# V products in quads over four column groups, and attention denominators split between GpSimd and ScalarE

### Which function is being tuned?

```python
H, E, L, S = 16, 32, 512, 8192
q = (Q @ Wq + bq).reshape(B, L, H, E)
k = (K @ Wk + bk).reshape(B, S, H, E)
v = (V @ Wv + bv).reshape(B, S, H, E)
scores = jnp.einsum('blhe,bshe->bhls', q, k)
A = jax.nn.softmax(scores / np.sqrt(E), axis=-1)
out = jnp.einsum('bhls,bshd->blhd', A, v).reshape(B, L, H * E)
return out @ We + be
```

### What does the change do?

V products: four key tiles instead of three are multiplied at a time, one in each of the four groups of 32 columns, and no products with ones are made for key tiles. The attention's cycle becomes four pairs, eight maximum tiles and the V products of eight key tiles; a head has eight cycles, and the last two quads of V products of a head are issued in the first cycle of the next. `prob` has eight pairs of slots instead of six.

Denominators: the keys' chunks 0, 3, 6, 9, 12 and 15 (2, 4, ..., 12 for the first head) are summed from the maximum pass: once VectorE has the maximum of such a tile, ScalarE takes the exponential of the same PSUM tile against that maximum, with an accumulated sum per query (`part`); the bank of the ring comes free after that. When the head's maximum is known, ScalarE computes the factor that brings each partial sum to it, VectorE multiplies and adds, and four transposing matmuls put the result beside the other sums. The other ten chunks' pairs are added on GpSimd, 19 additions a head instead of 20.

Around it: queries are stored negated, so that the maximum becomes a minimum and the exponential has scale -1; the copies of outputs and of sums from PSUM move from ScalarE to VectorE; the first eight maximum tiles of a head are computed one head earlier; in the projections, ScalarE makes the partial sums of the first head (24 tiles).

```diff
-CYCLE = 3
-CYCLES = -(-KEYT // (2 * CYCLE))
-MAX_ITEMS = (7, 7, 7, 7, 7, 6, 6, 6, 6, 5, 0)
+PAIRS = KEYT // 2
+QUADS = KEYT // 4
+CYCLE = 4
+CYCLES = PAIRS // CYCLE
+PER_CYCLE = 8
 SUM_CYCLE = 3
-PASS1 = [("max", k // TT, k % TT) for k in range(NCH * TT)]
+NEG_CYCLE = CYCLES - 2
+AHEAD = PER_CYCLE
+SUMMED = tuple(range(0, NCH, 3))
+SUMMED_FIRST = tuple(range(2, NCH - 2, 2))
+NSUM = len(SUMMED)
+def summed(h):
+    return SUMMED_FIRST if isinstance(h, int) and h == 0 else SUMMED
+def pool_pairs(h):
+    return [p for p in range(PAIRS) if p * 2 * P // CH not in summed(h)]
+POOL_ADDS = len(pool_pairs(0)) - 1
+def pool_adds(h, p):
+    pairs = pool_pairs(h)
+    return max(1, pairs.index(p)) if p in pairs else 0
+def mixed(tiles):
+    with_sum, without = [e for e in tiles if e[0] in SUMMED], [e for e in tiles if e[0] not in SUMMED]
+    out, half = [], len(tiles) // 2
+    for n in range(len(tiles)):
+        due = ((n + 1) * NSUM * TT + half) // len(tiles) > (n * NSUM * TT + half) // len(tiles)
+        out.append(with_sum.pop(0) if due else without.pop(0))
+    return out
+PASS1 = mixed([(k // TT, k % TT) for k in range(NCH * TT)])
...
+SLOTS = 8
...
+    first, one_more, two_more = h == 0, h < H - 1, h < H - 2
+    left = [("max", 1, c, t) for c, t in PASS1[AHEAD:]] if one_more else []
+    left += [("max", 2, c, t) for c, t in PASS1[:AHEAD]] if two_more else []
+    out, place = [], 0
     for c in range(CYCLES):
-        start = sum(MAX_ITEMS[:c])
-        mine = [] if last else [("item", number(k)) + PASS1[k] for k in range(start, start + MAX_ITEMS[c])]
-        pairs = [("st", p) for p in range(c * CYCLE, min(PAIRS, (c + 1) * CYCLE))]
-        cuts = [mine[0:1], mine[1:3], mine[3:5], mine[5:]]
-        for n, pair in enumerate(pairs):
-            out += cuts[n] + [pair]
-        for cut in cuts[len(pairs):]:
-            out += cut
+        mine, left = left[:PER_CYCLE], left[PER_CYCLE:]
+        for n in range(CYCLE):
+            share = PER_CYCLE // CYCLE
+            out += [("item",) + kind for kind in mine[n * share:(n + 1) * share]] + [("st", c * CYCLE + n)]
         if c == SUM_CYCLE and not first:
-            out.append(("item", SUM, "sum", 0, 0))
-        if c > 0:
-            out += [("pv", 2 * (c - 1)), ("pv", 2 * (c - 1) + 1)]
-    if not last:
-        out.append(("item", ITEMS - 1, "neg", 0, 0))
-    return out + [("pv", r) for r in range(2 * (CYCLES - 1), TRIPLES)]
-def ring_at(h, k):
-    banks, bank = len(RING), k % len(RING)
+            out.append(("item", "sum", 0, 0, 0))
+        if c > 0 or not first:
+            back, block = (0, c - 1) if c > 0 else (1, CYCLES - 1)
+            out += [("pv", back, 2 * block), ("pv", back, 2 * block + 1)]
+        if c == NEG_CYCLE and one_more:
+            out.append(("item", "neg", 1, 0, 0))
...
+                    if sums:
+                        for t in range(TT):
+                            eng.wait_ge(first_low, 4 * (i - 2) + t + 1)
+                            eng.activation(unread[:, :], psum[:, FIRST, :], ACT.Exp, scale=-1.0,
+                                           bias=mx[:, t, :][:, bass.ds(c - 2, 1)],
+                                           accum_out=part[:, 0, t, :][:, bass.ds(i - 2, 1)]).then_inc(first_taken, 1)
...
+                    for k, p in enumerate(pool_pairs(h)):
+                        if k == 0:
+                            continue
                         if k == 1 and use_over:
-                            taken(eng, ring_at(h - 1, SUM))
-                        eng.wait_ge(exp_done, h * PAIRS + (3 * k + 2) // 2 + 1)
-                        tiles = [(3 * n + 1 + SLOTS * u) % (2 * SLOTS) for n in (0, k)]
-                        pair = prob[:, tiles[1]:tiles[1] + 2, :]
+                            taken(eng, ring_of(h - 1, "sum"))
+                        eng.wait_ge(exp_done, h * PAIRS + p + 1)
...
-                def copy_out(h):
-                    eng.wait_ge(pv_done, TRIPLES * (h + 1))
-                    eng.activation(osb[:, :], psum[:, OUT, :], ACT.Copy).then_inc(sums_out, 1)
-                def take_sum(h, u, stores):
-                    at = ring_at(h, SUM)
-                    eng.wait_ge(ring_ready, at[0] + 1)
-                    wait(eng, s_attst[1 - u], 64 * stores)
-                    eng.activation(att[1 - u][:, :], psum[:, RING[at[2]], :], ACT.Copy)\
-                       .then_inc(ring_free[at[2]], 1)
-                def step(h, u, stores, first=False):
-                    if not first:
-                        copy_out(h - 1)
-                    for p in range(PAIRS):
+                def sum_tile(e, i, u):
+                    _, place, _, heads, kc, qt = e
+                    h = i * 2 + u
+                    at = ring_at(h, place)
+                    eng.wait_ge(low_ready, len(WITH_SUM) * (h + heads - 1) + WITH_SUM.index((kc, qt)) + 1)
+                    to = part[:, (u + heads) % 2, qt, SUMMED.index(kc):SUMMED.index(kc) + 1]
+                    eng.activation(unread[at[2]][:, :], psum[:, RING[at[2]], :], ACT.Exp, scale=-1.0,
+                                   bias=mx[:, qt, kc:kc + 1], accum_out=to).then_inc(ring_free[at[2]], 1)
+                def factors(h):
+                    eng.wait_ge(beyond_ready, h + 1)
+                    eng.activation(factor[:, :, :], beyond[:, :, :], ACT.Exp).then_inc(factor_ready, 1)
+                def from_ring(entries, i, u):
+                    for e in entries:
+                        if e[2] == "neg":
+                            factors(i * 2 + u + 1)
+                        elif e[2] == "max" and e[4:] in WITH_SUM and not (e[3] == 1 and isinstance(i, int) and i < 0):
+                            sum_tile(e, i, u)
+                def step(i, u):
+                    h = i * 2 + u
+                    earlier = []
+                    for e in schedule(h if isinstance(h, int) else MIDDLE):
+                        if e[0] == "item":
+                            earlier.append(e)
+                        if e[0] != "st":
+                            continue
+                        p = e[1]
                         eng.wait_ge(st_ready, h * PAIRS + p + 1)
-                        back, q = slot_before(u, p)
-                        wait(eng, pv_done, (h * TRIPLES - (TRIPLES if back > p else 0)) + triples_through(q))
-                        if not (first and back > p):
-                            eng.wait_ge(pool_added, (h * POOL_ADDS - (POOL_ADDS if back > p else 0)) + pool_adds(q))
-                        at, b = 2 * slot_of(u, p), p % 2
-                        eng.activation(prob[:, at:at + 2, :], psum[:, 2 * b:2 * b + 2, :], ACT.Exp)\
+                        before = (h, p - SLOTS) if p >= SLOTS else (h - 1, p - SLOTS + PAIRS)
+                        if not (isinstance(h, int) and before[0] < 0):
+                            eng.wait_ge(pv_done, before[0] * QUADS + before[1] // 2 + 1)
+                            adds = pool_adds(*before)
+                            if adds:
+                                eng.wait_ge(pool_added, before[0] * POOL_ADDS + adds)
+                        at, b = 2 * (p % SLOTS), p % 2
+                        eng.activation(prob[:, at:at + 2, :], psum[:, 2 * b:2 * b + 2, :], ACT.Exp, scale=-1.0)\
                            .then_inc(exp_done, 1)
-                        if p == CYCLE * (SUM_CYCLE + 1) - 1 and not first:
-                            take_sum(h, u, stores)
-                step(0, 0, 0, first=True)
-                step(1, 1, 0)
-                step(2, 0, 0)
-                step(3, 1, 1)
-                with eng.Fori(2, H // 2 - 1) as i:
-                    step(i * 2, 0, i - 1)
-                    step(i * 2 + 1, 1, i)
-                step(H - 2, 0, H // 2 - 2)
-                step(H - 1, 1, H // 2 - 1)
+                        from_ring(earlier, i, u)
+                        earlier = []
+                    from_ring(earlier, i, u)
...
-                        for j, (left, right) in enumerate(((sel[:, 0:E], osb[:, :]), (sel[:, E:2 * E], osb[:, :]),
-                                                           (ones[:, :], pool_sum[n][:, 0, :]),
+                        for t in range(TT):
+                            cols = slice(t * P, (t + 1) * P)
+                            eng.matmul(psum[3 * E:P, bank, cols], rest[n][:, t, :], ident[:, :], start=True, stop=True,
+                                       tile_position=(0, 3 * E))
+                        for j, (left, right) in enumerate(((sel[:, :], osb[:, :]), (ones[:, :], pool_sum[n][:, 0, :]),
                                                            (ones[:, :], pool_sum[n][:, 1, :]))):
...
-                    tiles = range(3 * r, min(3 * r + 3, KEYT))
-                    eng.wait_ge(exp_done, h * PAIRS + tiles[-1] // 2 + 1)
-                    for n in tiles:
-                        tile = prob[:, 2 * slot_of(u, n // 2) + n % 2, :]
```

(159 more changed lines are left out.)

118 lines of the change are left out of this document (79 added, 39 removed).

### Where does the old version spend its time?

The page is one execution under the profiler, slowest core; times in us unless marked ns, Lnnn a source line. Parts: engine busy times, 40 slices in busy tenths (PEclk is TensorE's granted clock), DMA queues, the critical chain, the costliest instruction groups (busy, mean ns, idle before and its releaser), DMA issues. The chain is left out here.

```text
span 1833.1 us, 25754 instructions
## 1 busy us (share of the span) xinstructions
PE 1756.1 (96%) x8624; PEld 1133.4 (62%) x8624; DVE 1056.2 (58%) x1514; ACT 776.6 (42%) x852; POOL 981.5 (54%) x385
## 2 busy tenths in 40 slices
PE   7899999979999999999999999999858899999999
PEld 6788888855444444444444444444336788888887
DVE  5434444537777777777777777777974272222222
ACT  4111111204555555555555555555623243333331
POOL 3000000126888878888788887888845054444441
PEclk9999999988999999999999999999978899999999
DMA  7476666557333332333323333232013032223320
GB/s 264 155 234 194 195 195 194 172 147 186 80 94 82 83 89 75 97 80 83 89 72 99 78 85 89 72 96 75 23 47 138 23 115 92 92 92 99 105 70 23
DMA packets 106720, 200.40 MB, mean 109 GB/s; under 512 B 9472, under 2 KB 42240, under 8 KB 98480
## 3 DMA queue, kind: packets, MB, share of 16 engines
q1 hardware_dynamic: 55328, 146.08, 28.2%
q10 hardware_dynamic: 50976, 52.43, 8.5%
q0 software_dynamic: 368, 1.25, 0.2%
HBM read 142.32 MB, written 57.41 MB: 109 GB/s over the span
## 5 line engine op out<-in xcount | busy, mean ns | idle before, releaser
L738 POOL TENSOR_TENSOR pool_sum<-pool_sum,prob 128x1024 f32<-128x1024 f32 x304 | 728.2, 2396 | 89.6 <-ACT prob L772 68.3
L919 DVE TENSOR_REDUCE mx<-psum 128x1 f32<-128x512 f32 x976 | 609.0, 684 | 183.7 <-PE psum L824 182.2
L772 ACT ACTIVATE prob<-psum 128x1024 f32<-128x1024 f32 x512 | 504.7, 1023 | 351.3 <-PE psum L854 328.0
L824 PE MATMUL psum<-ks,qmax 96*128 96x512 f32 x976 | 388.0, 445 | 15.0 <-DMA ks<-kl_scratch 13.4
L836 PE MATMUL psum<-prob,vh 128*32 128x512 f32 x2048 | 339.9, 601 | 0.9 <-ACT prob L772 0.9
L824 PEld LDWEIGHTS psum<-ks,qmax 96*128 96x128 f32 x976 | 185.5, 190 | 246.3 <-issue 132.1
L836 PE MATMUL psum<-prob,ones 128*32 128x512 f32 x704 | 336.0, 600 | 0.0
L854 PE MATMUL psum<-qexp,ks 98*128 98x512 f32 x1024 | 325.5, 403 | 6.2 <-ACT prob L772 6.1
L1078 POOL TENSOR_TENSOR bl<-raw,bh 128x2048 fp32r<-128x2048 f32 x38 | 175.2, 4615 | 268.4 <-ACT bh L1074 268.4
L854 PEld LDWEIGHTS psum<-qexp,ks 98*128 98x128 f32 x1024 | 185.6, 191 | 63.6 <-ACT prob L772 29.2
L836 PEld LDWEIGHTS psum<-prob,vh 128*32 128x32 f32 x2048 | 77.4, 109 | 153.3 <-issue 113.0
(11 more groups left out here) (153 smaller groups left out, 2062.1 us busy)
## 6 DMA issues: line engine op xcount, KB each, us to landing
ks<-kh_scratch SPq DMA_DIRECT2D x128, 256.0 KB, 4.1
kh_scratch<-khi ACTq DMA_DIRECT2D x16, 1024.0 KB, 4.2
kl_scratch<-klo ACTq DMA_DIRECT2D x16, 1024.0 KB, 6.3
v_scratch<-vsb ACTq DMA_DIRECT2D x16, 1024.0 KB, 5.1
ks<-kl_scratch SPq DMA_DIRECT2D x64, 256.0 KB, 4.7
vh<-v_scratch SPq DMA_DIRECT2D x16, 1024.0 KB, 4.9
raw<-w1T_dram SPq DMA_DIRECT2D x16, 1024.0 KB, 5.3
raw<-w2T_dram SPq DMA_DIRECT2D x16, 1024.0 KB, 5.3
```

The source lines that it names most:

```text
L738: eng.tensor_tensor(pool_sum[u][:, :, :], so_far, pair, ALU.add).then_inc(pool_added, 1)
L772: eng.activation(prob[:, at:at + 2, :], psum[:, 2 * b:2 * b + 2, :], ACT.Exp)\
L824: ins = eng.matmul(psum[:, bank, :], qmax[n][0:3 * E, qt * P:(qt + 1) * P], ks[n][0:3 * E, kc * CH:(kc + 1) * CH], start=True, stop=True)
L919: ins = eng.tensor_reduce(mx[:, qt, kc:kc + 1], src, AX.X, ALU.max)
```

### How fast was the old version?

| | before |
|---|---|
| median of 3 runs | 1836.72 us |
| the profiled execution, its own time | 1834.97 us |
| span of the profile | 1833.1 us |
| TensorE matmul busy | 1756.1 us (96%) |
| VectorE busy | 1056.2 us (58%) |
| GpSimd busy | 981.5 us (54%) |
| ScalarE busy | 776.6 us (42%) |
| busy in the attention from 900 to 961 us: TensorE, VectorE, ScalarE, GpSimd | 60.71, 44.07, 33.37, 50.97 of 61 us |
| granted TensorE clock there | 1.00 |

### What did the forecast say?

TensorE was taken to set the attention's pace at 57.5 us a head; 5.2 us saved less 1 us gave about 53.2 us. 15 x 4.3 us plus 2.4 us, 67 us less, gave 1769 us, range 1735 to 1808 us.

### Faster or slower?

Slower: a run takes 11.3% more time than it did.

The kernel takes 2044.92 us (2033.75 to 2050.27, four runs), against 1836.57 us in the same comparison: a ratio of 1.1132, 95% interval 1.1109 to 1.1156. The forecast of 1769 us, with a range of 1735 to 1808 us, had the wrong sign.

What follows compares the result with a forecast made beforehand.

Steps and rivals of the forecast that it cites:

- the hold: Ring of three PSUM banks, summed tiles held through VectorE and ScalarE: 1 us a head taken back from the 5.2 us.
- The step that failed first: Attention, work summed per engine: ScalarE about 45 or 50 us a head, VectorE about 45, GpSimd 45.2, none above 52.
- the strongest way to the other side: TensorE stalls at 24 held banks behind ScalarE's pair and summed tile; 0.3 us a tile gives 1867 us; slower: 0.08.
- The step that failed second: V products on TensorE: 16 groups a head instead of 22, 6 x 0.86 = 5.2 us less.
- ScalarE's 24: Exponentials of 128x512 a head: at least 14.3 us from a 597 ns copy; accumulation perhaps 0.2 us each.

### Why was the prediction wrong?

The main cause. TensorE writes the maximum tiles into a ring of PSUM banks, and VectorE reads them there. A maximum tile that is also summed keeps its PSUM bank until ScalarE has taken the exponential, and the ring has only three banks. With the bank freed by VectorE and ScalarE doing the same 24 exponentials a head on a tile in SBUF, the kernel took 1833.7 us instead of 2044.9: the hold costs 211 us, which is all of the loss of 208 us and the 3 us that the rest of the change gained. In 500 us of attention 447 maximum tiles were reduced with the hold and 561 without it, so a head took 71.6 and 57.0 us. The difference of 14.6 us is 0.61 us for each of the 24 tiles.

The step that failed first: the prediction summed each engine's work, found none above 52 us a head (ScalarE at 45 to 50), and took 1 us a head for the hold. The hold cost 14.6 us. Sums of work don't price a hold. ScalarE was in fact no limit: it was busy 66% of the time with the hold and 82% without. What counts is how far TensorE can run ahead: while a stretch is on in which ScalarE alternates between a pair (1.03 us) and a summed tile (0.68 us, and 0.20 us to read the accumulator), TensorE has 1.71 us of work in 3 us; and in the blocks of V products, when ScalarE could catch up, no tiles are there. The prediction did name this as the strongest way to the other side, with a stall of 0.3 us a tile and 1867 us, and gave all slower outcomes a chance of 0.08. The mechanism of that rival was right, but its size came out twice as large: 0.61 us a tile, lower clock included, is 14.6 us a head, far above the 5.2 us that were to be gained.

The second thing left out: the clock. In the trace before, it was at 1.00 in the attention, and the prediction let it stay there. With waits of 0.90 and 0.39 us close together, it was granted at 0.58 and 0.57 in the next windows, and a block of V products took 3.18 us instead of 1.92. With two extra matmuls in front of each such wait, 48 a head, the clock went back to 1.00 and the kernel took 2010.0 us instead of 2044.9. It got 35 us faster with more work and the hold in place. How the rest of the 211 us divides between plain waiting and clock isn't settled, since the extra matmuls had waits of their own.

ScalarE's order is no cure. With the summed tile taken before the pair instead of behind it, the kernel took 2002.3 us: TensorE's waits for the ring shrank, and waits for the pairs' exponentials took their place.

The step that failed second: 6 groups of V products of 0.86 us saved were counted as 5.2 us a head saved. The TensorE time is truly gone, but without any exponentials on maximum tiles the kernel took 1819.4 us, only 17 us less than before, where 5.2 us in each of 16 heads would make 83. Two things took the rest. First, the ring ties TensorE to VectorE: in a cycle (eight maximum tiles, four pairs and a block of V products, the V block) VectorE reduced its eight tiles in 4.88 us and then stood idle for 1.56 us during the V block, and the sum of the two, 6.43 us, was the cycle, whatever TensorE had left. With reductions over half the columns the cycle fell to 5.86 us, so this took 0.57 us in each of eight cycles, 4.6 us a head. The kernel before was close to the same limit: in its cycles of six tiles VectorE reduced for 3.78 us without a break and paused for 1.20 us. It didn't yet set their pace, since they took 4.98 us with short reductions too. So the pauses, which make up most of the 101.4 us in 500 that VectorE stood idle before its reductions, were little room: as soon as TensorE got faster, VectorE was the limit. Second, once a head VectorE merges the partial sums between two reductions: 0.95 us for the sum over chunks and, in the kernels without the exponentials, 0.17 to 2.3 us for the product before it. With full reductions TensorE waited 1.0 us for this in each head, and with short ones 2.1 to 2.3 us; the V block behind the wait was slow (2.9 us or more instead of 1.92) in three heads of nine and in six of nine (700 to 1200 us). By the cycles of the trace the merging takes 2.4 to 4.9 us a head with short reductions. That explains why the two kernels with short reductions stood only 21 us apart, 1793.7 and 1772.4 us, but no run took the merging away.

What held: a copy of the size took 597 ns before, and the exponential took 0.68 us plus 0.20 us for the accumulator, so ScalarE's 24 were 21 us a head, where the prediction had 14.3 to 19. Their load by itself, the 1833.7 us against 1819.4 us without them, was about 14 us over the whole kernel.

### What carries over to other kernels?

When a second reader is added to a buffer of a short ring, price the hold and not the work: find the time from the producer's start to the last reader's end, with what that reader does first in its own order, and compare it with the time in which the ring turns. Engines at 50% to 80% don't show the danger. Time that is cut from TensorE is saved only as far as no cycle of another engine through the ring sets the pace instead; look whether that engine works back to back and then pauses, which is close to a limit even when its busy share is 75%. And a stall of TensorE can cost twice: once as wait, and once for the matmuls that follow at half the clock.

### What did the runs show of the hardware?

The clock was low after some short waits, and not after others like them. In the kernel without the exponentials, each head has one wait of 1.0 us in its first cycle. Here are the windows around that of one head (932.73 to 933.74) and of the next (989.56 to 990.57): length; busy us and instructions of TensorE, its weight loads, VectorE, ScalarE and GpSimd; clock; DMA share; GB/s.

```profile
932.00:934.50 2.50, 1.49 (x7) 0.73 (x5) 2.47 (x6) 1.32 (x2) 0.00 (x0) 1.00 0.24 54
934.50:938.00 3.50, 3.50 (x17) 0.59 (x16) 0.98 (x2) 1.02 (x1) 2.08 (x1) 0.52 0.00 0
...
989.00:991.40 2.40, 1.39 (x6) 0.60 (x4) 2.40 (x4) 1.16 (x2) 0.00 (x0) 1.00 0.16 38
991.40:995.00 3.60, 3.56 (x23) 1.49 (x23) 2.46 (x5) 1.32 (x2) 2.25 (x1) 1.00 0.07 18
```

In the first head the clock is 0.52 in the stretch of the V block, which took 3.60 us; in the second it stays at 1.00, and the V block took 1.92 us, though TensorE's work in the cycle before the wait was the same. Of nine such waits from 700 to 1200 us, three had a slow V block of 3.60 us or more behind them. So a single short wait makes the fall possible, not certain; what decides it stays open here.

A product of 24 columns on VectorE, with both inputs in SBUF, took 0.17 us or 2.0 to 2.1 us. In the kernel without the exponentials and with short reductions it ended at 903.86 and, in the next head, at 958.52; GpSimd's additions ended at 903.82 and 958.48. In the kernel without the exponentials and with full reductions GpSimd was idle at that point (its additions ended at 930.59, the product began at 931.92), and the product took 0.17 us. The Trainium skill ("SBUF — State Buffer", "SBUF: two separate sides") says that VectorE instructions with two SBUF inputs and GpSimd share a pair of ports that one of them holds for a whole instruction; both pairs of times agree with it.

The old scaling of the maximum, with its source in SBUF, had a median of 1.65 us, and the new one, from PSUM, of 0.155 us. It has one SBUF input, so the rule as told here doesn't reach it. No run moved any of these operands alone, so all this is read from the traces and not tested.
